# Row maxima turned before they are split, norms finished on GpSimd, wider stack reads, and new engine orders

## The edit

The epsilon addition and the shift of each layernorm go from VectorE to GpSimd. TensorE turns the fp32 maxima of four heads, and ScalarE and VectorE read the high and the low part out of PSUM. The rows of q and k of both lanes are ordered by dimension, and each half of a stack is read back by three transfers with a broadcast. Each of q and k and each of its parts bounces by a transfer of its own. The tables of marks are replaced; below are a part of VectorE's and of TensorE's.

```diff
 def norm(L, t):                                     # GpSimd
     s = L.s
+    pool.wait_ge(s["mv"], due(L, "mv", t, NT))
+    G.tensor_tensor(L.ve[:, :], L.mv[:, :, 1], epsc[:, :], ALU.add).then_inc(s["ve"], 1)
+    G.tensor_tensor(L.neg[:, :], L.mv[:, :, 0], minus[:, :], ALU.mult).then_inc(s["neg"], 1)
     pool.wait_ge(s["ve"], due(L, "ve", t, 1))
     G.tensor_tensor(L.rstd[:, :], L.ve[:, :], halfc[:, :], ALU.pow).then_inc(s["rstd"], 1)
+    pool.wait_ge(s["neg"], due(L, "neg", t, 1))
+    pool.wait_ge(s["rstd"], due(L, "rstd", t, 1))
+    G.tensor_tensor(L.shift[:, :], L.neg[:, :], L.rstd[:, :], ALU.mult).then_inc(s["shift"], 1)

 def norm(L, X, t):                                  # VectorE, after bn_stats and bn_aggr
-    dve.wait_ge(s["mv"], due(L, "mv", t, NT))
-    V.tensor_scalar(L.ve[:, :], L.mv[:, :, 1], LN_EPS, None, ALU.add).then_inc(s["ve"], 1)
-    yield mark(kind)
-    dve.wait_ge(s["rstd"], due(L, "rstd", t, 1))
-    V.scalar_tensor_tensor(L.shift[:, :], L.mv[:, :, 0], -1.0, L.rstd[:, :],
-                           ALU.mult, ALU.mult).then_inc(s["shift"], 1)

 # VectorE, maxima of head n
 for k, tiles in enumerate(S1_TILES):
+    if k == 1 and n and n % NT == 0:
+        yield at2("NM", n // NT - 1)
+        shift_low(n // NT - 1, t)
...
-        if n % NT == NT - 1:
-            V.tensor_scalar(nt[:, 0, gs], mxs[:, gs], -1.0 / SHIFT, None, ALU.mult).then_inc(s["nh"], 1)
-            V.scalar_tensor_tensor(nt[:, 1, gs], mxs[:, gs], -1.0 / SHIFT, nt[:, 0, gs],
-                                   ALU.mult, ALU.subtract).then_inc(s["nl"], 1)
+def shift_low(q, t):
+    dve.wait_ge(s["nh"], due(L2, "nh", t, q + 1))
+    V.scalar_tensor_tensor(nmt[:, q % 2, 1, :], bank_of(L2, ("NM", q))[0:NT * NT, 0:P], -1.0 / SHIFT,
+                           nmt[:, q % 2, 0, :], ALU.mult, ALU.subtract).then_inc(s["nl"], 1)

 # TensorE
-    T.transpose(into[:, :].bitcast(F16)[:, 0:P], nt[:, :, :].rearrange("p a g -> p (a g)"),
-                identh[:, :]).then_inc(s["nm"], 1)
+    T.transpose(into[0:NT * NT, 0:P], mxs[:, NT * NT * q:NT * NT * (q + 1)],
+                ident[:, :]).then_inc(s["nm"], 1)

 # ScalarE
-    A.activation(nmt[:, g % 2, :], bank_of(L2, ("NM", g))[:, :].bitcast(F16)[:, 0:P],
-                 ACT.Copy).then_inc(s["nmt"], 1)
+    A.activation(nmt[:, g % 2, 0, :], bank_of(L2, ("NM", g))[0:NT * NT, 0:P], ACT.Copy,
+                 scale=-1.0 / SHIFT).then_inc(s["nh"], 1)

 # SyncE, the reads of a half: 16 in lane 1 and 6 in lane 2 before, 3 in both after
+    dims, rows = (by_row, P) if L is L1 else (by_dim, PARTS)
+    for part in range(2):
+        k_rows = dims[half, 1, :, part].rearrange("(d o) h s -> d o (h s)", o=1)
+        sp.dma_start(L.kst[part:rows:2, of_half, :].rearrange("p h s -> p (h s)"),
+                     k_rows.broadcast_to([rows // 4, 2, stacks * S])).then_inc(L.landed[half], 16)
+    sp.dma_start(L.qst[0:rows, of_half, :].rearrange("p h s -> p (h s)"),
+                 q_rows.broadcast_to([rows // 2, 2, stacks * S])).then_inc(L.landed[half], 16)

 # setup: the columns of the weights are reordered while they are split, for q and k of both lanes
-split_weights(0, BQ)
+split_by_dim(AQ)
+split_weights(AV, BQ - AV)
 split_by_parity(BQ)
-split_by_parity(BK)

 MARKS = { 1: { "dve": {
-    "NL": [82.7, 88.8, 98.4, 106.9, 113, 119.4, 127.5, 11.5, 18.4, 21.9],
+    "NL": [84.4, 88.1, 97.2, 104, 109.8, 115.3, 123.4, 7.7, 17.9, 24],
 ...
   "pe": {
-    "NT": [81.6, 88, 97.5, 106, 112.1, 118.6, 126.6, 10, 17.5, 21],
+    "NT": [83.5, 89.8, 96.3, 103, 108.9, 114.5, 122.6, 6, 16.9, 20.7],
```

More of the change, by code:

```diff
@@ L53 @@
 PAIR = P // 2
-NORM = dict(bn=4, tick=1, mv=4, ve=1, rstd=1, shift=1, xn=4, xt=2, xh=2, xl=2)
-OUTS = dict(v=2, vh=2, sh=4, sl=4, bounced=64, wo=2, xres=2)
+NORM = dict(bn=4, tick=1, mv=4, ve=1, neg=1, rstd=1, shift=1, xn=4, xt=2, xh=2, xl=2)
+OUTS = dict(v=2, vh=2, sh=4, sl=4, bounced=128, wo=2, xres=2)
 FFN = dict(up=8, hf=8, hh=8, hl=8, xb=1, dn=2, xffn=2)
@@ L65 @@
 PER2 = dict(
-    NORM, **OUTS, pr=4, xs=8, t1=4, t2=4, y=4, s1=48, mx=64, nh=4, nl=4, nm=4, nmt=4, mrow=128, s2=48, pexp=48,
+    NORM, **OUTS, pr=4, xs=8, t1=4, t2=4, y=4, s1=48, mx=64, nh=4, nl=4, nm=4, mrow=128, s2=48, pexp=48,
     pv=4, ev=4, tp=4, prec=4, tb=4, ot=2, oh=2, ol=2,
@@ L69 @@
 PERF = dict(NORM, **FFN, store=16)
-LANDED = {1: 2 * 4 * 2 * 16, 2: 6 * 16}
+LANDED = {1: 3 * 16, 2: 3 * 16}
 CUT = 7
@@ L80 @@
         "sync": {
-            "T": [28],
-            "PA": [61.6, 75.6],
+            "T": [29.3],
+            "PA": [61.8, 88],
         },
         "pool": {
[L85 to L89, removed]
+            "N": [81.8, 88.7, 94.5, 100.4, 108, 115, 118.1, 6.2, 13.3, 19.2],
+            "NP": [81.9, 90.9, 97.8, 102.7, 111.3, 117.2, 121.1, 8.4, 19.1, 29.5],
+            "T": [38.6],
+            "PA": [0, 49.8, 52.3, 61.4, 62.5],
+            "ST": [76.6, 78.4],
         },
         "act": {
[L92 to L100, removed]
+            "N": [81.1, 88, 93.8, 99.7, 107.3, 111.3, 116.9, 5.3, 16.1, 19.3],
+            "NT": [86.8, 93.4, 96.9, 103.7, 109.5, 115, 123.1, 7.4, 17.5, 23.7],
+            "T": [40],
+            "TT": [42.5],
+            "PA": [46.6, 48.6, 50.7, 52.2, 59.3],
+            "V": [59.8, 67],
+            "SK": [68, 70.2, 72.6],
+            "RM": [75.9],
+            "ST": [76.1, 77.8],
         },
         "dve": {
[11 rows of a table removed]
[10 rows of a table added]
         },
         "pe": {
[11 rows of a table removed]
[11 rows of a table added]
         },
@@ L130 @@
         "sync": {
-            "PB": [18.1, 28.9],
-            "N": [45.3, 60.5, 74.5, 90.5],
+            "PB": [18.3, 29.7],
+            "N": [42.3, 60.7, 73.6, 86.8],
         },
         "pool": {
-            "T": [2.7],
-            "PB": [11.3, 13.9, 17.4, 20.9],
+            "T": [1.9],
+            "PB": [13.2, 16.5, 20, 23.1],
         },
         "act": {
[L139 to L147, removed]
+            "T": [3.3],
+            "TT": [6.4],
+            "PB": [12.1, 15, 18.2, 19.7],
+            "PH": [17.6, 19.2, 23.1, 25.7],
+            "V": [27.5, 30.5],
+            "NM": [42, 60.3, 73.3, 86.5],
+            "NS": [47.1, 55.7, 57.6, 61.8, 63.7, 68.9, 71.3, 74.6, 79.2, 82.6, 85.2, 86.7, 91.6, 95.6, 97.1, 98.4],
+            "EV": [67.5, 80.6, 93.3, 103.2],
+            "OT": [108.3, 108.8],
         },
@@ L150 @@
             "T": [0],
[L151 to L158, removed]
+            "TT": [7.9],
+            "PB": [14.5, 16.1, 19.6, 21.8, 29.2],
+            "PL": [0, 19, 21.2, 28],
+            "N": [31.4, 34.5, 37.8, 39.4, 41, 44.9, 54.2, 56.5, 59.8, 62.6, 67.1, 70.5, 72.8, 75.6, 81.2, 84.2],
+            "NM": [42.3, 60.7, 73.6, 87],
+            "TP": [69.9, 83.6, 96.5, 106.2],
+            "OT": [109, 110],
+            "WO": [112.2, 117.9],
         },
         "pe": {
[L161 to L170, removed]
+            "TT": [4.2],
+            "PB": [9.3, 12.7, 15.6, 17.3],
+            "V": [18.6, 21.9],
+            "N": [30.9, 33.7, 36.7, 38.8, 40.4, 44.3, 48.4, 56, 59.2, 62.1, 66.6, 69.9, 72.2, 75, 80.5, 83.4],
+            "NM": [41.4, 59.9, 73, 85.9],
+            "NS": [46.4, 55.2, 57.1, 61.3, 63.3, 68.5, 70.9, 74.2, 77.1, 82.1, 84.8, 86, 89.7, 95.1, 96.6, 97.9],
+            "PV": [64.4, 78.3, 90.9, 100.8],
+            "TP": [69.2, 83, 95.9, 105.6],
+            "OT": [107.2, 107.6],
+            "WO": [110.7, 113],
         },
@@ L174 @@
         "pool": {
-            "FT": [6.7],
-            "XB": [23.5],
-            "UP": [25.9, 27, 28.4, 29.7, 31, 32.2, 33.6, 34.9],
+            "FT": [4.8],
+            "XB": [25.6],
+            "UP": [28, 29.4, 30.6, 32.4, 35.3, 37.5, 39.9, 41.1],
         },
         "act": {
[L180 to L183, removed]
+            "FT": [7.6],
+            "FTT": [16],
+            "UP": [26.2, 28, 29.2, 31, 33.9, 36, 37.3, 38.6],
+            "END": [58.9],
         },
         "dve": {
[L186 to L189, removed]
+            "FT": [2.9],
+            "FTT": [16.7],
+            "DN": [48.5, 55.7],
         },
         "pe": {
[L192 to L195, removed]
+            "FTT": [14.8],
+            "UP": [19.9, 21.1, 27, 28.7, 31.9, 35, 35.8, 37.5],
+            "DN": [37.6, 51.8],
+            "DM": [38.3, 38.5, 39.5, 39.7, 39.9, 40.2, 41.2, 42.4],
         },
@@ L199 @@
         "pool": {
-            "FT": [67.9],
-            "XB": [72.6],
-            "UP": [89.6, 90.8, 92.2, 93.4, 106.1, 107.2, 109.2, 111.1],
+            "FT": [60],
+            "XB": [79.3],
+            "UP": [85.3, 91.8, 96.7, 103.6, 104.7, 110.2, 112.3, 113.8],
         },
         "act": {
-            "FT": [70.4],
-            "FTT": [77.2],
-            "UP": [85.5, 87.7, 90.8, 92, 96.8, 104.2, 107.5, 109.7],
+            "FT": [65],
+            "FTT": [78.2],
+            "UP": [83.9, 89.1, 90.3, 100.7, 102, 104.8, 106, 112.4],
         },
         "dve": {
[L210 to L213, removed]
+            "FT": [58.1],
```

(140 more changed lines are left out.)

## What the kernel has to compute

```python
x = x + attn_a(layernorm(x))   # linear attention: sq = elu(q)+1, sk = elu(k)+1
                               # causal sums of sk*v and sk, mixed with 4 fixed memories by a gate
x = x + ffn(layernorm(x))      # ternary weights, 256 -> 1024 -> 256, relu
x = x + attn_b(layernorm(x))   # rope, causal softmax(q k / 4) v
x = x + ffn(layernorm(x))      # the same ffn weights
```

## Baseline

| what | value |
|---|---|
| median of three runs | 2299.41 us (2298.86 to 2301.97) |
| the profiled execution, its time and its span | 2303.04 us, 2301.3 us |
| TensorE busy | 1904.0 us, 83% |
| VectorE busy | 1617.6 us, 70% |
| ScalarE busy | 1361.3 us, 59% |
| GpSimd busy | 1140.6 us, 50% |
| packets, bytes | 101756, 126.64 MB |
| mean granted TensorE clock | 0.936 |

### Profiler output for the unedited kernel

The page is one execution under the profiler, slowest core; times in us unless marked ns, Lnnn a source line. Parts: engine busy times, 40 slices in busy tenths (PEclk is TensorE's granted clock), DMA queues, the critical chain, the costliest instruction groups (busy, mean ns, idle before and its releaser), DMA issues. The chain is left out here.

```text
span 2301.3 us, 53268 instructions
## 1 busy us (share of the span) xinstructions
PE 1904.0 (83%) x18306; PEld 1207.5 (52%) x18306; DVE 1617.6 (70%) x3890; ACT 1361.3 (59%) x2694; POOL 1140.6 (50%) x978
## 2 busy tenths in 40 slices
PE   0447798989899898989889898989889898988786
PEld 0224455655555555555555555655555555555443
DVE  5546686968777786968777786968777786966351
ACT  0215375666667575666667575666667575665554
POOL 0236347364655547364655547364655547363322
PEclk9757799999999999999999999999999999999998
DMA  3101312304031322303032221304032221303020
GB/s 104 55 10 55 65 57 47 84 5 99 30 70 60 66 66 47 84 9 95 29 70 61 66 66 47 84 2 102 30 65 66 66 66 47 84 2 66 9 58 10
DMA packets 101756, 126.64 MB, mean 55 GB/s; under 512 B 19760, under 2 KB 88496, under 8 KB 97456
## 3 DMA queue, kind: packets, MB, share of 16 engines
q1 hardware_dynamic: 93104, 115.10, 19.8%
q10 hardware_dynamic: 8448, 8.39, 1.1%
HBM read 80.95 MB, written 42.47 MB: 54 GB/s over the span
## 5 line engine op out<-in xcount | busy, mean ns | idle before, releaser
L1268 DVE TENSOR_REDUCE mxs<-bank 128x1 f32<-128x128 f32 (+3 forms) x1024 | 428.0, 482 | 79.7 <-PE bank L1561 78.8
L907 ACT ACTIVATE place<-bank 128x512 f32<-128x512 f32 (+1 forms) x768 | 349.7, 532 | 104.4 <-PE bank L1575 103.1
L669 POOL TENSOR_TENSOR place<-am,place 128x512 f16<-128x512 f32 x256 | 291.0, 1157 | 203.2 <-ACT place L813 203.2
L659 POOL TENSOR_TENSOR place<-place 128x512 f16<-128x512 f32 x256 | 300.7, 1182 | 69.6 <-ACT place L801 64.0
L1559 PE MATMUL bank<-kst,qst 96*128 96x128 f16 (+3 forms) x1024 | 250.8, 306 | 33.5 <-DVE mxs L1268 16.9
L1420 PE MATMUL bank<-w2q,place 128*128 128x256 f16 x2048 | 248.2, 274 | 5.8 <-ACT place L798 4.2
L644 POOL TENSOR_TENSOR rstd<-ve,halfc 128x4 f32<-128x4 f32 x64 | 64.8, 1012 | 364.6 <-DVE ve L1043 364.6
L1573 PE MATMUL bank<-qst,kst 128*128 128x512 f16 (+3 forms) x1024 | 230.7, 302 | 14.6 <-DVE mxs L1268 6.5
L697 POOL TENSOR_TENSOR place<-place 128x512 f16<-128x512 f32 x64 | 83.1, 1301 | 280.9 <-ACT place L837 259.8
L1561 PE MATMUL bank<-mask_qk,identb 128*128 128x128 bf16 x1024 | 218.2, 222 | 0.0
L1420 PEld LDWEIGHTS bank<-w2q,place 128*128 128x128 f16 x2048 | 195.3, 98 | 40.8 <-ACT place L798 11.7
(11 more groups left out here) (162 smaller groups left out, 4134.9 us busy)
## 6 DMA issues: line engine op xcount, KB each, us to landing
by_head<-place SPq DMA_DIRECT2D x64, 256.0 KB, 2.3
qst<-by_head SPq DMA_DIRECT2D x256, 64.0 KB, 2.3
kst<-by_head SPq DMA_DIRECT2D x256, 64.0 KB, 2.3
by_dim<-place SPq DMA_DIRECT2D x64, 256.0 KB, 2.5
kst<-by_dim SPq DMA_DIRECT2D x64, 256.0 KB, 4.7
qst<-by_dim SPq DMA_DIRECT2D x128, 128.0 KB, 5.5
xa<-x SPq DMA_DIRECT2D x16, 512.0 KB, 4.0
out<-xg ACTq DMA_DIRECT2D x16, 512.0 KB, 3.4
```

The source lines that it names most:

```text
L659: G.tensor_tensor(L.hl[:, m, :], L.hf[:, m % 2, :], L.hh[:, m, :], ALU.subtract).then_inc(s["hl"], 1)
L669: G.tensor_tensor(alp[:, n % 2, k, :], am[:, k, :], ahp[:, n % 2, k, :], ALU.subtract).then_inc(s["al"], 1)
L907: A.activation(pf[h % SLOTS][:, S2_COL[k]:S2_COL[k] + S2_W[k]], bank_of(L2, ("S2", h, k))[:, 0:S2_W[k]], ACT.Exp, scale=D ** -0.5 / RS ** ...
L1268: V.tensor_reduce(mxs[:, g:g + 1], bank_of(L2, ("S1", n, k))[:, Q_AT[i]:Q_AT[i] + (i + 1) * P], AX, ALU.max).then_inc(s["mx"], 1)
```

## Forecast, written ahead of the run

TensorE was taken to bound the loop, with some 14 us idle a turn to win. 2299 us less 53 (4.1 us in 13 turns) plus 3 at the start gave about 2250 us, range 2210 to 2300.

## On the chip

About level: a run takes 0.32% less time than it did.

The changed kernel takes 2293.99 us (2274.81 to 2305.03, 20 runs) against 2301.36 us (2298.85 to 2303.91, 20 runs) of the kernel before. The ratio is 0.9968, with a 95% interval of 0.9954 to 0.9983. That is 7 us less, clear of the noise but only 0.3%, where about 50 us (2%) were forecast. The profiled execution took 2286.95 us, with a span of 2285.2 us, so it is one of the quicker ones of the changed kernel.

A forecast was written before the change was run, and what follows sets the result against it.

The forecast's parts named there:

- that difference of 4.1 us a turn: Loop: last marks of the old and new tables, 127.5 and 123.4, taken as the saving per turn; 53 us over 13 turns.
- VectorE's work off the path: VectorE's small steps in the loop: 6 us a turn removed, said to be off the bound by themselves.
- they count through the orders: Loop: VectorE's removed 6 us a turn gain through the new tables' last mark, 123.4 against 127.5.
- The stack reads: Lane 1's sixteen reads a half become three, on a queue that rarely delayed TensorE; given nothing.
- GpSimd's small operations: Norms: three tiny operations added beside the 1012 ns power, on GpSimd with 45% of the period free.
- The strongest way to the other side: 64 norms: small GpSimd operations nearly as long as the power, norms some 2 us later, TensorE waits half; about 2315 us.
- The start: Start of the kernel: the strided weight splits cost about 3 us.

## Review

### Why the prediction was wrong

The prediction said 2250 us, with a range of 2210 to 2300, by this sum: 4.1 us less in each of 13 turns of the loop, and 3 us more at the start. The kernel took 2294 us against 2301, so 7 of the 50 us came.

- **Main cause.** VectorE's loop body no longer stayed where it could be run again without a fetch. The change adds nine instructions to VectorE's setup (75 instead of 66) and takes twelve a sequence out of the lanes, and so moves the body in the stream and shortens it. Queue 14, a queue of instructions, then moved 82 packets instead of 23, five in every steady turn where it had moved none; VectorE stood idle for 2.76 us at each return of the loop, and TensorE's wait for the masked product behind it grew from 24.9 to 60.6 us in the loop. With sixteen meaningless writes added to VectorE's setup the changed kernel took 2249.8 us, 22 packets, and 0.19 us at that return. With 257 such writes it took 2293.97 us and 84 packets. The kernel before, moved by 113 such writes, took 2329.85 us and 84 packets. So about 44 of the 52 us by which the change beats the kernel before with its body in a good place were lost there.
- **The step that failed** is "if that difference of 4.1 us a turn holds in 13 turns it is 53 us". That term took the difference of the last marks of the two tables as the difference of the turns. The turn went from 129.6 to 129.4 us, 0.2 and not 4.1. Nothing in the sum stood for the return of the loop, where the last instruction of VectorE's turn, the first norm of lane 2, the masked product of lane 1 and TensorE follow one another: the stall there cost 129.4 - 126.3 = 3.1 us a turn, read against the same kernel with the sixteen writes.
- **The size of the term.** With the body back in place a turn took 126.3 us, 3.3 less than before and not 4.1; over 13 turns that is some 43 us and not 53. The part after the last load of x, which holds the end of the thirteenth turn, gave 13.5 us (349.9 to 2247.5 - 1911.1 = 336.4); some 10 of these the prediction had not counted, an estimate from 3.3 us a turn. That this kernel's total agrees with 2250 is partly luck.
- **VectorE's work off the path: right as far as it goes, and incomplete.** The prediction took some 6 us a sequence off VectorE, 94 us in all, and called that off the bound by itself. VectorE's busy time fell by 62.5 us and the loop did not follow. The four groups of small steps that went (114.1 us) and the split out of PSUM that came (17.7 us) did make 96.4 us less, but 18.2 us returned at a step that the change did not touch, the product `winv`. And "they count through the orders" was too simple: the new tables alone, on the old steps, took 2398.25 us, where TensorE waited 3.7 us a turn for lane 2's q rows (44.9 us in the loop). Orders, steps and reads win together, and none of the runs splits the gain among them.
- **The stack reads were given nothing**, as their queue rarely delayed TensorE. That held for the old orders only: TensorE's wait for lane 2's q rows was 3.9 us in the loop before, 44.9 with the new orders on the old reads and steps, and 17.9 in the changed kernel. So this wait came with the new orders, and what the new reads alone give back is not separated. It is not what hid the gain, since it was 18.5 us in the kernel of 2249.8 us too.
- **GpSimd's small operations.** The strongest way to the other side, that each would take nearly as long as the power of 1012 ns, fell: they took 201 to 203 ns.
- **The start** was to cost 3 us, for the strided weight splits. VectorE's first norm did come later, at 70.70 us instead of 66.23, but the first load of x in the loop came at 395.1 us instead of 396.4, so the total paid nothing for it.

The Trainium skill has a rule that bears on this, on the page "Runtime: NRT & Kernel Launch", section "Instruction fetch mechanics": an engine holds a window of two pages of instructions, and a taken branch whose target is outside it forces a fetch before execution goes on. The trace agrees with the stall: 2.76 us at the return with a packet of queue 14 inside it, and 22 or 23 packets where the body stayed against 82 to 84 where it did not. The page gives refills in blocks of 16 KiB; here a packet of queue 14 has 0.67 MB / 82, about 8 KB, and the five of a turn are no whole number of such blocks, so the measurement differs in size.

### What to carry to other kernels

When a loop's turn does not shrink although its waits do, look at the seam: an engine idle on "issue" ahead of its first instruction of a turn, together with packets on a queue of kind "instruction" in every turn, was here a body that is fetched again. Then move the loop by a few harmless instructions before judging the change, and move the kernel before as well: the changed kernel had two times here, 2294 and 2250 us, with nothing but such instructions between them, and the old one 2302 and 2330. A table of orders belongs to the steps that it was laid out for; alone, on the old steps, it cost 99 us.

### What the runs showed of the hardware

- A kernel with fewer instructions can stall more. VectorE executed 3707 instead of 3890 instructions and gained a stall of 2.7 us at each return of the loop; the place of the body decided it, as sixteen more instructions ahead of it took the stall away. Which places are good was seen only in samples: the body of the changed kernel as it is and moved by 257 writes was fetched again, moved by 16 it was not; that of the kernel before was not, and moved by 113 it was.
- TensorE waits at the return too, with or without the change: ahead of its first products there it stood idle for 1.67 us before, 2.02 after and 1.92 with the sixteen writes. What holds it there is not shown.
- The clock falls at the seam, with or without the change. In the changed kernel the granted clock read 0.92, 0.50 and 0.50 in three stretches of 5.4 us around it, half speed being the level of 1.2 GHz; TensorE was busy for only 2.07 and 1.96 us of the first two. In the kernel before it read 0.91, 0.50 and 0.64, and TensorE was busy for 2.33 and 3.60 us of the first two. After the change, and then before it:

```profile
1133.80:1139.20 5.40, 2.07 (x24) 1.54 (x21) 1.26 (x3) 0.28 (x1) 0.68 (x1) 0.92 0.04 8
1139.20:1144.60 5.40, 1.96 (x30) 1.51 (x31) 4.65 (x22) 2.13 (x5) 1.73 (x6) 0.50 0.01 3
1144.60:1150.00 5.40, 4.49 (x26) 2.97 (x25) 3.04 (x7) 4.18 (x9) 4.51 (x6) 0.50 0.01 3
```

```profile
1140.20:1145.60 5.40, 2.33 (x26) 1.78 (x24) 5.07 (x16) 0.28 (x1) 1.47 (x2) 0.91 0.03 6
1145.60:1151.00 5.40, 3.60 (x36) 2.75 (x36) 3.22 (x14) 3.28 (x7) 1.50 (x2) 0.50 0.01 3
1151.00:1156.40 5.40, 4.60 (x15) 1.98 (x15) 3.62 (x10) 2.40 (x5) 2.82 (x3) 0.64 0.00 0
```

- A small step on VectorE can be held by GpSimd, and the order has a say in which one. Two timelines of the kernel before, VectorE and GpSimd:

```profile
1087.77 2.22 DVE L1279 SCALAR_TENSOR_TENSOR nt<-mxs,nt 128x16 f16<-128x16 f32 x1
```

```profile
1087.62 2.34 POOL L653 TENSOR_TENSOR xf<-xf,b2bc 128x1024 f32<-128x1024 f32 x1 [4.27 <-ACT place L764]
```

The split of the maxima took 2.22 us instead of its least, 0.17, and ended at 1089.99 us, when GpSimd's addition ended (1089.96). By the Trainium skill, page "SBUF — State Buffer", section "SBUF: two separate sides", VectorE and GpSimd share a pair of ports under an exclusive lock, held for a whole instruction; a VectorE operation with two inputs in SBUF, as this one, takes part in it against a GpSimd operation that reads SBUF. This pair of rows agrees. With the new orders alone the same split took 0.175 us on average instead of 0.837, so the orders alone end this hold. In that run another step grew: `winv`, which the change leaves as it is and whose two inputs also lie in SBUF, took 1.39 us on average there and 0.21 before. Its groups before the change and after it:

```profile
L1161 DVE TENSOR_TENSOR winv<-wrec,wsum 128x32 f32<-128x32 f32 x32 | 5.2, 205 | 1.7
```

```profile
L1153 DVE TENSOR_TENSOR winv<-wrec,wsum 128x32 f32<-128x32 f32 x32 | 23.4, 770 | 1.7
```

In one turn after the change the two products took 3.00 us and ended at 1221.26 us, when GpSimd's addition ended (1221.20).
